# Local attention over 32 tokens on one core: the output product moved to the bank of transposed q, and the masks written by eight 64x32 products

## The chip, the cores and the metric

The kernel runs on one core of one Trainium2 chip. The time is device microseconds from the start to the end of one execution, and the figure compared is the median over several executions. One execution was also profiled, instruction by instruction; all rows below are from it. TensorE (PE in the rows, with PEld for its weight loads), VectorE (DVE), ScalarE (ACT), GpSimd (POOL) and SyncE (SP, which issues the DMAs) each run their own list of instructions in order and wait for each other through semaphores.

## The reference

Four blocks run one after another over 4 sequences of 1,024 tokens with 128 channels: a latent attention, a stack of six layers with local attention over 32 tokens, a gated recurrence, and two layers of local attention over 64 tokens. The change is in the stack of six. Per layer, with 16 heads of 64 channels:

```python
q, k, v = split(shift_token(x) @ Wqkv)
q, k = rotary(l2norm(q)), rotary(l2norm(k))
# windows of 32 tokens; each query sees its own and the previous window
sim  = einsum('bhwie,bhwje->bhwij', bq, bk2) * 8
sim  = where((i < j) | (i > j + 32) | (j == -1), -max, sim)
out  = einsum('bhwij,bhwje->bhwie', softmax(sim), bv2)
x    = x + out.reshape(b, n, 1024) @ Wo
```

A feed-forward block with its norm follows in each layer.

## The kernel before

The class `Banded` does the local attention of one layer. Its work is cut into 64 units: 32 tiles of 128 tokens (8 for each sequence), and for each tile two groups `g` of 8 heads. Six layers make 384 units. For each unit TensorE does eight pieces of work, and one iteration of its written-out list has pieces of several units, in this order:

- `pe_qk(i+1)` (L974): q and k of the next unit, four instructions of 512 columns.
- `pe_scores(i-1)`: first two products with the identity write the masks into banks 5 and 6 (L997, bf16, 256 columns each), then the scores are added onto them (L1007). The scores are 64x32 products: a half `p` of the rows (64 channels of one head of a pair) by a block `b` of 32 queries, so eight places in the array; there are 64 instructions.
- `pe_project_out(i-3)` (L1054): the product with Wo, eight instructions into `p_wo`, 128 columns of bank 2.
- `pe_transpose_weights(i-2)` (L1016): four transposes of the softmax weights into bank 7.
- `pe_v(i)` (L1027): v of a unit into bank 2, eight instructions on two halves of the array's columns.
- `pe_values(i-2)` (L1045): weights times v into the second halves of banks 5 and 6.
- `pe_transpose(i)` (L984): q into bank 3 and k into bank 4, eight transposes.

Bank 2 therefore serves two uses in turn. `pe_project_out` waits until v has been copied out of it (`s_v_copied`), and `pe_v` waits until the output has been read from it and added to x (`s_output_added`, VectorE's L1181).

The other engines, per unit: VectorE takes the maxima of the scores (L1158), subtracts them (L1163), adds the output (L1181), multiplies q and k of the next unit by the rotary tables (L1139, L1143), sums squares (L1151) and sums the weights (L1169, L1172), in this order. ScalarE copies the transposed weights (L1110), takes the exponential (L1104), copies the values' product out (L1127), copies q and k out of banks 3 and 4 (L1095, L1099) and v out of bank 2 (L1117), stages the next tile on every second unit (L1067, L1069), makes the first guess of the norm (L1084, L1088) and squares q and k (L1078). GpSimd adds the rotary parts (L1209), clamps (L1186), divides the weights (L1220), refines the norm (L1192 to L1202) and normalises (L1215). SyncE moves v by 32 tokens with six DMAs for each unit.

`done(eng, sem, n)` makes an engine wait until unit `n` has passed the step that raises `sem`. The mask table `mask_p` holds, for each of the 128 rows, 64 columns for each tile `t` of a sequence. For `t` above 0 a row's mask depends only on its place in the block of 32 and on whether the block is even or odd; in the first tile of a sequence (`t` = 0) the first block also has no previous window.

Of the kernel before, what the change touches and what calls it, by code (L numbers as in the profile page):

```python
# [13 lines left out]
P = 128  # L14
# [6 lines left out]
HD = 64  # L21
GH = 8
GW = GH * HD
# [846 lines left out]
class Banded:  # L870
# [61 lines left out]
    def phase(self, sp_work=None):  # L932
        nc, m, s, att = self.m.nc, self.m, self, self.att
        U, G, NT, NB = self.U, self.G, self.NT, self.BLOCKS
        UNITS = SEQS * TILES * G
        H2 = HD // 2
        SHIFTS = 16 * 6
        ps = m.psum
        p_qk, p_v, p_qt, p_kt, p_et = ps[:, 0:2, :], ps[:, 2, :], ps[:, 3, :], ps[:, 4, :], ps[:, 7, :]
        p_wo = ps[:, 2, 0:P]  # L940
        p_s = ps[:, 5:7, 0:GW // 2].rearrange("p b (c t) -> p b c t", t=HD)

        def flat(ap):
# [2 lines left out]
        def split(n):  # L946

            return n // G, n % G

        def done(eng, sem, n):  # L950

            if n >= 0:
                eng.wait_ge(sem, n + 1)
# [6 lines left out]
        def k_place(tile, g, block):  # L960

            b = (tile * NB + block) % (NT * NB)
            return 1024 * g + 512 * (b % 2) + 128 * (b // 2)
# [13 lines left out]
        def pe_transpose(pe, n):  # L977
            done(pe, s.s_normalised, n)

            done(pe, s.s_q_copied, n - 1)  # L980
            done(pe, s.s_k_copied, n - 1)
            for side, bank in ((0, p_qt), (1, p_kt)):
                for c in range(4):
                    mm = nc.tensor.transpose(bank[:, c * P:(c + 1) * P], s.qkr[:, n % 2, side, c * P:(c + 1) * P], m.ident[:, :])  # L984
            mm.then_inc(s.s_transposed, 1)

        def pe_scores(pe, n):

            tile, g = split(n)
            done(pe, s.s_less_maxima, n - 1)  # L990
            done(pe, s.s_output_copied, n - 2)

            done(pe, s.s_q_copied, n)
            done(pe, s.s_k_copied, n)
            t = tile % TILES
            for p in range(2):
                nc.tensor.matmul(ps[:, 5 + p, 0:GW // 2], m.ident_bf[:, :], att.mask_p[:, t:t + 1, :].to_broadcast([P, 4, HD]),  # L997
                                 start=True, stop=True, skip_group_check=True)
            for c in range(4):
                for b in range(NB):  # L1000
                    even, odd = (b, b - 1) if b % 2 == 0 else (b - 1, b)
                    at, to = k_place(tile, g, even), k_place(tile, g, odd)
                    step = to - at
                    for p in range(2):
                        rows = slice(HD * p, HD * (p + 1))
                        keys = s.kt[rows, at + 32 * c:at + 32 * c + 2 * step].rearrange("p (s x) -> p s x", s=2)[:, :, 0:32]
                        mm = nc.tensor.matmul(ps[32 * b:32 * (b + 1), 5 + p, HD * c:HD * (c + 1)], s.qt[rows, c, 32 * b:32 * (b + 1)], keys,  # L1007
                                              start=False, stop=True, skip_group_check=True)
            mm.then_inc(s.s_scores, 1)
# [9 lines left out]
        def pe_v(pe, n):  # L1019
            tile, g = split(n)  # L1020

            done(pe, s.s_v_copied, n - 1)
            done(pe, s.s_output_added, n - 3)
            for b in range(2):
                for p in range(2):
                    at = (2 * G + g) * GW + p * GW // 2
                    mm = nc.tensor.matmul(ps[HD * p:HD * (p + 1), 2, b * GW // 2:(b + 1) * GW // 2], s.h[:, tile % NT, HD * b:HD * (b + 1)],  # L1027
                                          att.wqkv[:, at:at + GW // 2], start=True, stop=True, skip_group_check=True)
            mm.then_inc(s.s_v_projected, 1)
# [18 lines left out]
        def pe_project_out(pe, n):  # L1048
            done(pe, s.s_output_copied, n)

            done(pe, s.s_v_copied, min(n + 2, UNITS - 1))
            done(pe, s.s_output_added, n - 1)
            for c in range(4):
                mm = nc.tensor.matmul(p_wo, att.wo[:, 4 * split(n)[1] + c, :], s.ot[:, c, :], start=c == 0, stop=True, skip_group_check=True)  # L1054
            mm.then_inc(s.s_output_projected, 1)
# [184 lines left out]
        with nc.Block() as block:  # L1240
# [9 lines left out]
            @block.tensor  # L1250
            def _(pe):
                for i in range(-1, UNITS + 3):
                    unit(pe_qk, pe, i + 1)
                    unit(pe_scores, pe, i - 1)
                    unit(pe_project_out, pe, i - 3)
                    unit(pe_transpose_weights, pe, i - 2)
                    unit(pe_v, pe, i)
                    unit(pe_values, pe, i - 2)
                    unit(pe_transpose, pe, i)
# [37 lines left out]
class Mla:  # L1297
# [10 lines left out]
    UNITS = SEQS * MLA_HEADS // HB  # L1308
# [930 lines left out]
```

## Time and profile before

| what | value |
|---|---|
| median of 3 executions | 6276.74 us (6269.03 to 6283.18) |
| the profiled execution | 6272.9 us, of which the span from first to last instruction is 6271.1 us |
| TensorE busy | 5260.9 us, 84% |
| VectorE, ScalarE, GpSimd busy | 3982.3, 3658.2, 3077.1 us |

A busy share is an average over all blocks. What a change inside the units is worth is read from the order of events within one unit, since 384 units follow one another at an even pace.

### The profile page before, as it was taken

What the parts mean: (1) busy time and instruction counts of PE and PEld (TensorE: products, weight loads), DVE (VectorE), ACT (ScalarE), POOL (GpSimd) and SP (SyncE); (2) the same over time, 40 slices, a digit from 0 to 9 for tenths busy, and PEclk for the clock granted to TensorE, in tenths of its full rate; (3) what the DMA queues carried; (4) which work ended last, traced back from release to release, by engine and by line L of the source; (5) the groups of instructions that cost most, each with busy time, mean ns of one, the idle gap of its engine ahead of it and who ended that gap; (6) DMA issues with size and microseconds to landing.
All of it is one profiled execution on the core that took longest, in us unless ns stands there. A gap on an engine that the chain in (4) does not pass through costs nothing. (4 is left out here: it accounts for less than half of the span.)

```text
span 6271.1 us, 192261 instructions
## 1 busy us (share of the span) xinstructions
PE 5260.9 (84%) x75418; PEld 3202.1 (51%) x75418; DVE 3982.3 (64%) x5953; ACT 3658.2 (58%) x8150; POOL 3077.1 (49%) x3879
## 2 busy tenths in 40 slices
PE   3888799978998899789987999799985568888887
PEld 1333366636664566546663666366642126644663
DVE  3777577737774577557754777377743548866884
ACT  2666577736774577547764777377742336654663
POOL 0000277717773577447762777177720016644660
PEclk7899899999999999999999999899997789999998
DMA  2000111101110111101110111011100000000000
GB/s 89 26 24 20 35 35 35 36 24 33 35 35 28 28 36 36 36 21 35 36 31 26 36 35 35 21 35 35 36 25 6 0 23 0 0 7 3 0 0 21
DMA packets 151831, 165.82 MB, mean 26 GB/s; under 512 B 47167, under 2 KB 116828, under 8 KB 149468
## 3 DMA queue, kind: packets, MB, share of 16 engines
q1 hardware_dynamic: 151004, 154.43, 9.1%
q8 instruction: 564, 9.24, 0.6%
q14 instruction: 263, 2.15, 0.1%
HBM read 45.07 MB, written 8.39 MB: 9 GB/s over the span
## 5 line engine op out<-in xcount | busy, mean ns | idle before, releaser
L1209 POOL TENSOR_TENSOR arena<-arena 128x1024 f32<-128x1024 f32 x384 | 906.4, 2360 | 786.6 <-issue 415.1
L1127 ACT ACTIVATE arena<-psum 64x256 f32<-64x256 f32 x1536 | 580.3, 378 | 559.9 <-PE psum L1045 546.6
L1158 DVE TENSOR_REDUCE att_mx<-psum 128x8 f32<-128x512 f32 x384 | 265.4, 691 | 875.7 <-PE psum L1007 875.7
L974 PE MATMUL psum<-arena 128*128 128x512 f32 x1536 | 747.9, 610 | 83.6 <-ACT arena L1072 60.2
L1215 POOL TENSOR_TENSOR arena<-arena,att_rinv 128x1024 f32<-128x1024 f32 x384 | 730.6, 1903 | 30.0
L261 POOL COPY xres<-xa 128x512 f32<-128x512 f32 x32 | 19.4, 613 | 1163.2 <-ACT xa L188 1163.2
L314 PE MATMUL psum<-hn,ffn_w 128*114 (+3 forms) x972 | 450.7, 615 | 118.5 <-ACT L332 118.5
L1027 PE MATMUL psum<-arena 128*64 128x256 f32 x3072 | 419.0, 390 | 137.5 <-DVE xb L1181 137.5
L1139 DVE TENSOR_TENSOR arena<-psum,arena 128x1024 f32<-128x1024 f32 x384 | 466.1, 1214 | 101.5 <-ACT arena L1078 101.5
L1143 DVE TENSOR_TENSOR arena<-psum,arena 128x512 f32<-128x512 f32 x768 | 490.1, 679 | 0.0
L1054 PE MATMUL psum<-arena 128*128 128x128 f32 x3072 | 458.6, 294 | 19.9 <-ACT arena L1127 19.9
L1045 PEld LDWEIGHTS psum<-arena 64*64 64x64 f32 x24576 | 394.5, 135 | 157.5 <-issue 157.5
L1674 DVE TENSOR_REDUCE arena<-psum 128x1 f32<-128x512 f32 (+3 forms) x768 | 380.4, 551 | 136.5 <-PE psum L1577 110.2
L1151 DVE TENSOR_REDUCE att_ssq<-arena 128x16 f32<-128x1024 f32 x384 | 463.4, 1207 | 0.0
L1045 PE MATMUL psum<-arena 64*64 64x32 f32 x24576 | 436.6, 220 | 10.3 <-issue 9.3
L984 PE MATMUL psum<-ident,arena 128*128 128x128 f32 x3072 | 420.6, 280 | 21.8 <-POOL arena L1215 21.8
L1110 ACT ACTIVATE arena<-psum 128x512 f32<-128x512 f32 x384 | 229.3, 597 | 346.2 <-PE psum L1016 346.2
L1220 POOL TENSOR_TENSOR arena<-arena,att_rden 128x512 f32<-128x512 f32 x384 | 400.3, 1042 | 56.0 <-DVE att_rden L1172 56.0
L974 PEld LDWEIGHTS psum<-arena 128*128 128x128 f32 x1536 | 269.1, 195 | 289.4 <-issue 223.8
L1650 ACT ACTIVATE arena<-psum 128x512 f32<-128x512 f32 (+3 forms) x768 | 322.8, 494 | 155.4 <-PE psum L1628 92.2
L1054 PEld LDWEIGHTS psum<-arena 128*128 128x128 f32 x3072 | 383.7, 196 | 55.6 <-ACT arena L1127 21.2
L1078 ACT ACTIVATE arena<-psum 128x1024 f32<-128x1024 f32 x384 | 386.3, 1006 | 15.0 <-PE psum L974 15.0
(215 smaller groups left out, 11431.1 us busy)
## 6 DMA issues: line engine op xcount, KB each, us to landing
arena<-arena SPq DMA_DIRECT2D x768, 64.0 KB
arena<-arena SPq DMA_DIRECT2D x1536, 32.0 KB
arena<-parts SPq DMA_DIRECT2D x384, 32.0 KB
arena<-in_L_wqkv SPq DMA_DIRECT2D x7, 1536.0 KB, 6.5
parts<-arena SPq DMA_DIRECT2D x16, 384.0 KB, 2.9
arena<-in_L_wo SPq DMA_DIRECT2D x7, 512.0 KB, 7.2
arena<-in_rope_L SPq DMA_DIRECT2D x2, 1408.0 KB, 6.1
ffn_w<-in_L_w SPq DMA_DIRECT2D x8, 341.0 KB
```

Of the source, the lines that this page charges most:

```text
L314: nc.tensor.matmul(bank[0:HC[c], c, :], s.w1[:, off[which] + HO[c]:off[which] + HO[c] + HC[c]], m.hn[:, at], start=True, stop=True, skip_g ...
L974: mm = nc.tensor.matmul(ps[:, side, :], s.h[:, tile % NT, :], att.wqkv[:, at:at + GW], start=True, stop=True, skip_group_check=True)
L984: mm = nc.tensor.transpose(bank[:, c * P:(c + 1) * P], s.qkr[:, n % 2, side, c * P:(c + 1) * P], m.ident[:, :])
L1027: mm = nc.tensor.matmul(ps[HD * p:HD * (p + 1), 2, b * GW // 2:(b + 1) * GW // 2], s.h[:, tile % NT, HD * b:HD * (b + 1)], att.wqkv[:, at: ...
L1045: mm = nc.tensor.matmul(ps[out, 5 + p, at:at + 32], v, s.et[rows, c, 32 * b:32 * (b + 1)], start=True, stop=True, skip_group_check=True)
L1054: mm = nc.tensor.matmul(p_wo, att.wo[:, 4 * split(n)[1] + c, :], s.ot[:, c, :], start=c == 0, stop=True, skip_group_check=True)
L1127: ins = nc.scalar.activation(dst, src, ACT.Copy)
L1139: nc.vector.tensor_tensor(s.cos[:, :, :].rearrange("p a (h d) -> p a h d", d=HD), src, tabs[:, :, 0, :].unsqueeze(2).to_broadcast([P, 2, G ...
L1143: ins = nc.vector.tensor_tensor(to[:, :, :, a * H2:(a + 1) * H2], src[:, :, :, (1 - a) * H2:(2 - a) * H2], tabs[:, :, 1, a * H2:(a + 1) * ...
L1151: nc.vector.reduce_sum(s.ssq[:, :], s.sq[:, :].rearrange("p (h d) -> p h d", d=HD), AX_X).then_inc(s.s_squares_summed, 1)
L1209: nc.gpsimd.tensor_tensor(flat(s.qkr[:, n % 2, :, :]), flat(s.cos[:, :, :]), flat(s.sin[:, :, :]), ALU.add).then_inc(s.s_rotated, 1)
L1215: nc.gpsimd.tensor_tensor(qk, qk, s.rinv[:, :].unsqueeze(2).to_broadcast([P, 2 * GH, HD]), ALU.mult).then_inc(s.s_normalised, 1)
```

## The change

The output product `p_wo` moves from bank 2 to the first 128 columns of bank 3, the bank of transposed q. With it the waits move: `pe_v` no longer waits for `s_output_added`; `pe_transpose`, which writes bank 3 next, does; and `pe_project_out` waits for q having been copied out of bank 3 in place of v having been copied out of bank 2.

For tiles with `t` above 0, the two mask products over the whole array are replaced by eight, one for each half of the rows and block of 32 queries, in the same places of the array as the scores. Each takes a 64x32 part of the identity and the 64 mask rows of its half. Tiles with `t` = 0 keep the two large products.

```diff
-        p_wo = ps[:, 2, 0:P]
+        p_wo = ps[:, 3, 0:P]
...
         def pe_transpose(pe, n):
             done(pe, s.s_normalised, n)
...
             done(pe, s.s_k_copied, n - 1)
+            done(pe, s.s_output_added, n - 3)
...
         def pe_scores(pe, n):
...
             for p in range(2):
-                nc.tensor.matmul(ps[:, 5 + p, 0:GW // 2], m.ident_bf[:, :], att.mask_p[:, t:t + 1, :].to_broadcast([P, 4, HD]),
-                                 start=True, stop=True, skip_group_check=True)
+                rows = slice(HD * p, HD * (p + 1))
+                if t:
+                    for b in range(NB):
+                        pick = HD * p + 32 * (b % 2)
+                        nc.tensor.matmul(ps[32 * b:32 * (b + 1), 5 + p, 0:GW // 2], m.ident_bf[rows, pick:pick + 32],
+                                         att.mask_p[rows, t:t + 1, :].to_broadcast([HD, 4, HD]), start=True, stop=True, skip_group_check=True)
+                else:
+                    nc.tensor.matmul(ps[:, 5 + p, 0:GW // 2], m.ident_bf[:, :], att.mask_p[:, t:t + 1, :].to_broadcast([P, 4, HD]),
+                                     start=True, stop=True, skip_group_check=True)
...
         def pe_v(pe, n):
...
             done(pe, s.s_v_copied, n - 1)
-            done(pe, s.s_output_added, n - 3)
...
         def pe_project_out(pe, n):
             done(pe, s.s_output_copied, n)
 
-            done(pe, s.s_v_copied, min(n + 2, UNITS - 1))
+            done(pe, s.s_q_copied, min(n + 2, UNITS - 1))
             done(pe, s.s_output_added, n - 1)
```

## Rows read from the trace of the kernel before

**Rows 1.** The profile's page: span, and busy time by engine with instruction counts.
```profile
span 6271.1 us, 192261 instructions
PE 5260.9 (84%) x75418; PEld 3202.1 (51%) x75418; DVE 3982.3 (64%) x5953; ACT 3658.2 (58%) x8150; POOL 3077.1 (49%) x3879
```

**Rows 2.** Windows over the six layers' units: busy us by engine, clock, DMA.
```profile
core 0: us, PE busy (x) PEld busy (x) DVE busy (x) ACT busy (x) POOL busy (x), PEclk, DMA share, GB/s
763.00:1281.00 518.00, 476.02 (x10257) 332.68 (x10255) 365.88 (x566) 362.67 (x878) 397.91 (x502) 1.00 0.14 35
...
sum 3107.00, PE 2855.81 PEld 1995.21 DVE 2194.25 ACT 2175.93 POOL 2389.14; mean PE 475.97 PEld 332.53 DVE 365.71 ACT 362.65 POOL 398.19
```

**Rows 3.** Waits of TensorE, whole span: total us, times, longest.
```profile
PE psum L1027 <- DVE xb L1181: 137.5, 365, 0.4
...
PE psum L997 <- ACT arena L1099: 89.6, 366, 1.9
```

**Rows 4.** Timeline of TensorE over one unit: start, duration, instructions, idle before.
```profile
2511.24 0.38 PE L997 MATMUL psum<-att_mask_prior,ident_bf 128*128 128x256 bf16 x2 [0.19 <-ACT arena L1099]
2511.55 0.86 PE L1007 MATMUL psum<-arena 64*32 64x64 f32 x64
2512.34 1.16 PE L1054 MATMUL psum<-arena 128*128 128x128 f32 x8
2513.34 0.60 PE L1016 MATMUL psum<-ident,arena 128*128 128x128 f32 x4
2514.32 1.08 PE L1027 MATMUL psum<-arena 128*64 128x256 f32 x8 [0.38 <-DVE xb L1181]
2515.33 1.14 PE L1045 MATMUL psum<-arena 64*64 64x32 f32 x64
2516.39 1.09 PE L984 MATMUL psum<-ident,arena 128*128 128x128 f32 x8
2517.32 1.88 PE L974 MATMUL psum<-arena 128*128 128x512 f32 x4
2519.39 0.38 PE L997 MATMUL psum<-att_mask_prior,ident_bf 128*128 128x256 bf16 x2 [0.19 <-ACT arena L1099]
```

**Rows 5.** Timeline of VectorE in the same unit.
```profile
2513.28 0.69 DVE L1163 TENSOR_TENSOR arena<-psum,att_mx 128x512 f32<-128x512 f32 x1
2513.89 0.28 DVE L1181 TENSOR_TENSOR xb<-psum,xa 128x128 f32<-128x128 f32 x1
...
2515.22 1.27 DVE L1143 TENSOR_TENSOR arena<-psum,arena 128x512 f32<-128x512 f32 x2
```

**Rows 6.** Timeline of ScalarE in the same unit and the next.
```profile
2513.97 0.60 ACT L1110 ACTIVATE arena<-psum 128x512 f32<-128x512 f32 x1 [1.13 <-PE psum L1016]
...
2516.53 1.54 ACT L1127 ACTIVATE arena<-psum 64x256 f32<-64x256 f32 x4 [1.44 <-PE psum L1045]
...
2518.59 0.66 ACT L1099 ACTIVATE arena<-psum 128x256 f32<-128x256 f32 x2
...
2522.12 0.60 ACT L1110 ACTIVATE arena<-psum 128x512 f32<-128x512 f32 x1 [0.50 <-PE psum L1016]
```

**Rows 7.** Timeline of TensorE in the third unit of the first layer.
```profile
771.78 0.66 PE L1016 MATMUL psum<-ident,arena 128*128 128x128 f32 x4 [0.76 <-POOL arena L1220]
772.37 1.08 PE L1027 MATMUL psum<-arena 128*64 128x256 f32 x8
...
774.84 0.33 PE L984 MATMUL psum<-ident,arena 128*128 128x128 f32 x1 [0.32 <-POOL arena L1215]
```

**Rows 8.** Groups by line: busy us, mean ns of one, idle before.
```profile
L1007 PE MATMUL psum<-arena 64*32 64x64 f32 x24576 | 330.6, 224 | 0.0
...
L997 PE MATMUL psum<-att_mask_prior,ident_bf 128*128 128x256 bf16 x768 | 145.6, 270 | 89.6 <-ACT arena L1099 89.6
```

**Rows 9.** Timeline of GpSimd: normalising, third unit, then two steady units.
```profile
772.88 1.90 POOL L1215 TENSOR_TENSOR arena<-arena,att_rinv 128x1024 f32<-128x1024 f32 x1
...
2513.32 1.90 POOL L1215 TENSOR_TENSOR arena<-arena,att_rinv 128x1024 f32<-128x1024 f32 x1
...
2521.99 1.90 POOL L1215 TENSOR_TENSOR arena<-arena,att_rinv 128x1024 f32<-128x1024 f32 x1
```

## The prediction

> **What bounds the kernel now.** I read the page first, then windows over the six layers, then TensorE's waits, and last one unit of the steady state engine by engine. On the page TensorE is the busiest engine with 84% of a span of 6271.1 us [rows 1]. That is an average, so I went to the stage that is changed: six stretches of 518 us (the last 517), one for each layer, make 3107 us, about half the span, and TensorE is busy in 2856 us of them, 92%, while GpSimd, the next, has 77% and VectorE 71%; the granted clock is at the upper level, 2.4 GHz [rows 2]. Two waits of TensorE there stand out by their count: 365 times `pe_v` (L1027) waits for VectorE to add the output to x, 137.5 us in all, and 366 times the masks (L997) wait for ScalarE's copy of k, 89.6 us [rows 3]. The change removes the first and leaves the second.
>
> The timeline of a steady unit shows what sets the pace. Masks start at 2511.24 and again at 2519.39, so a unit takes 8.15 us [rows 4]. From the masks TensorE goes through scores, output product, transposes of the weights, then stands 0.38 us before v; the values begin at 2515.33, 4.09 us after the masks [rows 4]. VectorE's add ends at 2514.17 (2513.89 plus 0.28), behind the subtraction of the maxima; v follows 0.15 us later [rows 4, 5]. When the values are done, ScalarE copies them out from 2516.53, then q and k until 2519.25, and the next masks start 0.14 us after that [rows 4, 6]. So the loop is: masks, scores, output product, transposes, v, values on TensorE, then ScalarE's copies, then masks again. Whatever is cut between masks and values shortens the unit, until another loop is longer. TensorE's transposes and qk run beside ScalarE's copies and have the 0.19 us to spare that the masks wait [rows 4].
>
> **Part one: the output product's bank.** It adds no instruction; it moves waits. v need no longer wait for the add. What it then costs is in the trace: in the third unit of a layer, before there is an output, v starts 0.07 us before the modelled end of the weights' transposes (771.78 plus 0.66 is 772.44; v at 772.37) [rows 7]. In the steady unit it starts 0.38 us after that end (2513.34 plus 0.60 is 2513.94) [rows 4]. The gain is thus not the 0.38 us of the wait alone but 0.45 us a unit, 365 times [rows 3]: 164 us.
>
> The moved waits. `pe_transpose` now waits for the add: that ends at 2514.17, and the transposes would start at 2516.39 less 0.45, 2515.94, so the wait costs nothing and has 1.8 us of cover; behind it on TensorE is only qk, which ScalarE's squares need [rows 4, 5]. `pe_project_out` waits for q of unit i-1, for which the scores in front of it have already waited: nothing. SyncE's list and its DMAs stay as they are.
>
> What could be late next, now that the second half of the unit comes earlier? The values need the copied weights: ScalarE ends that at 2514.57, the values would start at 2514.88, 0.31 us of room [rows 4, 6]. qk needs the rotary products: VectorE ends at 2516.49, qk would start at 2516.87, 0.38 us of room [rows 4, 5]. The transposes need the normalised q and k, and here the room is nearly gone, which I work out after the masks.
>
> **Part two: the masks.** For 56 of a layer's 64 units (`t` above 0), 336 in all, two products become eight. Before, the scores start 0.31 us after the first mask (2511.24 to 2511.55) [rows 4]. Of this the two products take 0.11 us each in the array (0.38 together, less 0.27 for one) [rows 4, 8], and 0.09 us is left over between the large products and the small ones of the scores. After, each of the eight has the same 256 columns, so the same 0.11 us, but in eight places of the array, those of the scores. The score instructions start 0.010 us apart (0.86 less 0.224, over 63) [rows 4, 8]; at that pace the eighth mask starts at 0.07 us. The first score then follows the first mask in its place at 0.11 us and the eighth at 0.18, which is where the pace of 0.010 would put it anyway. I take 0.12 us to the first score, so 0.19 us is gained: 336 times, 64 us.
>
> The bounds, since no row shows 64x32 products in bf16. Good end: the scores are held by nothing but the starts of eight masks, 0.08 us, a gain of 0.23 us. Bad end: the eight run one after another at 0.11 us each, 0.88 us in place of 0.31, a loss of 0.57 us. I stay near the good end because the score row itself is of this kind: 64 instructions of 64 columns, twice the columns of qk's four of 512, take 0.86 us where qk takes 1.88 [rows 4], so products in different places do overlap, more than four deep. A middle case is that the 12 added instructions (6 loads, 6 products) eat the gain because the scores are limited by their issue; then it is about 0.
>
> The Trainium skill has a rule against this change: "TensorE: Matmul & The Clock Gate", Part 3 on packing small matmuls, says that a weight load overlaps products in flight only where its row group differs. The masks are written four in a row for the same half of the rows. The trace speaks against the rule: v's eight instructions all use the same 128 rows and have 2,048 columns like qk's four, yet take 1.08 us where qk takes 1.88 [rows 4], so they do overlap. By the rule the change would come out at the 6237 us of the fourth rival below instead of the sum.
>
> **The sum.** 0.45 plus 0.19 is 0.64, so a unit of 7.51 us. 164 plus 64 is 228 us off the profiled execution's own 6272.9 us: 6045 us. The median of the runs is 3.8 us above the profiled one, so I give 6049 us as the median to expect. About 0.2% is what a measurement of this kernel can tell from no change, and this is 3.6%.
>
> Does another loop forbid 7.51? GpSimd's normalising ends at 2523.89 in a unit in which ScalarE also stages a tile [rows 9]; TensorE's transposes follow such an end by 0.06 us (772.88 plus 1.90 is 774.78, transposes at 774.84) [rows 7, 9]. They would start at 2516.39 plus 7.51, 2523.90, so they come 0.05 us late. The 0.19 us that TensorE waits before the masks covers that [rows 4]; beyond 0.19 it would lengthen the unit. That loop runs through two units, so the 0.14 us of cover that is left lets each unit fall by another 0.07 us, to about 7.4 us, and no further. In the other units normalising ends at 2515.22, 1.17 us ahead of the transposes [rows 4, 9], but it starts from VectorE's work behind the scores, and the 0.45 us cut and the shorter unit use most of that. ScalarE's idle time ahead of the weights' copy falls from 0.50 to 0.31 us in the units with a staged tile [rows 6]. So everything just fits.
>
> **The rivals.**
> - Only the bank gains. The masks come out even, since what overlap gives the added instructions take. For it: the score pace of 0.010 us may be an issue pace. Against: TensorE stands still ahead of the masks and can have the next instructions ready. Time: 6272.9 less 164 plus 3.8, 6113 us.
> - A new wait replaces part of the old. The transposes wait for GpSimd's normalising by more than the 0.19 us that is covered, and the unit stays at about 7.65 us. For it: the 0.05 us above, and that all of GpSimd's times vary a little. Against: the cover. Time: 0.50 us times 366, 183 us off, 6094 us.
> - It gains more: masks at the good end and some of the score pace too, down to the unit of 7.4 us. 0.45 times 365 plus 0.29 times 336 is 262 us off, 6015 us.
> - The masks overlap only between the two halves of the rows. The first four start 0.11 us apart, the fifth with the fourth, the eighth at 0.67 us; the first score comes 0.37 us later than before. 336 times 0.37 is 124 us back: 6237 us.
> - Slower than before. The eight mask products do not overlap at all and cost 0.88 us: 336 times 0.57 is 192 us back, 6272.9 less 164 plus 192 plus 3.8, 6305 us. It decides from 0.10 us a product: 164 over 336 is 0.49 us, plus the 0.31 of before is 0.80 for eight. The score row speaks against it.
> - That the change does not do what it says: the wait of v is one on the add in 365 of 384 units and nothing else is seen behind it, so I give this no case of its own.
>
> **How the numbers follow.** Forecast 0.60 (its own range 6020 to 6080 us), only the bank 0.17, a new wait 0.13, more gain 0.03, row halves 0.02, no overlap 0.05. The range 6012 to 6120 us takes in the first four, with their spread, and leaves out the last two. Faster by over 0.2% is the first five, 0.95; of the last case's 0.05 a partial overlap that ends within 0.2% gets 0.01, slower 0.04.
>
> **What would show it.** Right: no wait of L1027 on L1181; v starts at the modelled end of the weights' transposes; first score 0.11 to 0.15 us after the first mask; masks 7.5 us apart; a short wait of L984 for L1215 may show up. Wrong in part two: scores 0.3 us or more after the first mask, or masks starting 0.1 us apart. Wrong in part one: v waits for something else, or L997 follows L974 without waiting for ScalarE, which means that transposes and qk have become the path.

## The result and the profile after

The changed kernel takes 6045.83 us in the median (6042.44 to 6048.73, 4 runs), where the kernel before took 6278.65 us beside it. The ratio is 0.9631, with a 95% interval from 0.9614 to 0.9648: 3.7% faster. The forecast was 6049 us.

The page of the changed kernel: the span is 225 us shorter and TensorE's share is up. Its 4,032 instructions more (2,016 products, 2,016 loads) are 12 for each of 336 units.

```profile
span 6045.8 us, 196293 instructions
...
PE 5180.8 (86%) x77434; PEld 3176.5 (53%) x77434; DVE 3982.2 (66%) x5953; ACT 3674.3 (61%) x8150; POOL 3081.5 (51%) x3879
```

Windows over the six layers of the changed kernel, as in [rows 2], now 480 us each. TensorE is busy in 96% of them, against 92% before, and the clock is the same, at 2.4 GHz:

```profile
core 0: us, PE busy (x) PEld busy (x) DVE busy (x) ACT busy (x) POOL busy (x), PEclk, DMA share, GB/s
...
2637.00:3117.00 480.00, 460.58 (x10525) 327.06 (x10521) 365.65 (x566) 365.75 (x880) 399.08 (x502) 0.99 0.16 38
...
sum 2880.00, PE 2770.78 PEld 1967.14 DVE 2187.13 ACT 2193.06 POOL 2388.30; mean PE 461.80 PEld 327.86 DVE 364.52 ACT 365.51 POOL 398.05
```

TensorE's waits in the changed kernel. v is L1034 here, the output's add L1188, the small masks L1002, ScalarE's copy of k L1106. The 365 waits of v for the add [rows 3] have no successor: L1034 is not in the list at all. The masks' wait for k is listed 205 times for the small masks and 18 times for the large ones (L1005), where it was 366. The list leaves out idle time under 0.15 us; in the units that it does not list TensorE's pause has become shorter, 0.12 us in the median, because the transposes and qk ahead of it come a little later. ScalarE still sets the start of the masks: they follow the end of its copy of k by 0.14 us in the median, as before, and in the unit shown below too (2432.65 plus 0.66 is 2433.31, masks at 2433.45). A wait of the transposes (L985) for GpSimd's normalising (L1222) stands in the list with 25 us.

```profile
PE psum L1002 <- ACT arena L1106: 59.5, 205, 1.9
...
PE psum L985 <- POOL arena L1222: 25.2, 32, 2.5
...
PE psum L1005 <- ACT arena L1106: 3.4, 18, 0.2
```

```profile
2432.65 0.66 ACT L1106 ACTIVATE arena<-psum 128x256 f32<-128x256 f32 x2
```

The unit itself, TensorE in the changed kernel, to be held against [rows 4]:

```profile
2433.45 0.30 PE L1002 MATMUL psum<-att_mask_prior,ident_bf 64*32 64x256 bf16 x8
2433.56 0.85 PE L1015 MATMUL psum<-arena 64*32 64x64 f32 x64
2434.36 1.14 PE L1061 MATMUL psum<-arena 128*128 128x128 f32 x8
2435.34 0.60 PE L1024 MATMUL psum<-ident,arena 128*128 128x128 f32 x4
2435.87 1.08 PE L1034 MATMUL psum<-arena 128*64 128x256 f32 x8
2436.88 1.14 PE L1052 MATMUL psum<-arena 64*64 64x32 f32 x64
2437.95 1.09 PE L985 MATMUL psum<-ident,arena 128*128 128x128 f32 x8
2438.88 1.88 PE L974 MATMUL psum<-arena 128*128 128x512 f32 x4
2440.95 0.30 PE L1002 MATMUL psum<-att_mask_prior,ident_bf 64*32 64x256 bf16 x8 [0.19 <-ACT arena L1106]
```

Masks to masks is 7.50 us where it was 8.15. v starts 0.07 us ahead of the modelled end of the transposes (2435.34 plus 0.60 is 2435.94, v at 2435.87), as in the third unit of a layer before [rows 7]. The scores start 0.11 us after the first mask, where it was 0.31. Values to masks, where nothing was changed, is 4.07 us, and was 4.06.

### The profile page after: what moved, and what is told of

Same layout as the page of the kernel before. It is cut to its first block and busy times, and to the rows that moved or that the text cites. A ratio compares the mean times of both kernels' runs of the same rounds, so it can differ in the third digit from the quotient of the medians.

```text
span 6045.8 us, 196293 instructions
## 1 busy us (share of the span) xinstructions
PE 5180.8 (86%) x77434; PEld 3176.5 (53%) x77434; DVE 3982.2 (66%) x5953; ACT 3674.3 (61%) x8150; POOL 3081.5 (51%) x3879
## 5 line engine op out<-in xcount | busy, mean ns | idle before, releaser
L1222 POOL TENSOR_TENSOR arena<-arena,att_rinv 128x1024 f32<-128x1024 f32 x384 | 731.5, 1905 | 30.1
L985 PE MATMUL psum<-ident,arena 128*128 128x128 f32 x3072 | 421.9, 281 | 25.6 <-POOL arena L1222 25.2
L1034 PE MATMUL psum<-arena 128*64 128x256 f32 x3072 | 418.1, 393 | 0.0
```

Of the source, the lines that this page charges most:

```text
L1222: nc.gpsimd.tensor_tensor(qk, qk, s.rinv[:, :].unsqueeze(2).to_broadcast([P, 2 * GH, HD]), ALU.mult).then_inc(s.s_normalised, 1)
```

## The experiments

**The bank alone, and the masks alone.** The first has the new `p_wo` and its waits with the large masks; the second the old `p_wo` with the small masks.

```diff
 # bank alone, against the kernel before
-p_wo = ps[:, 2, 0:P]
+p_wo = ps[:, 3, 0:P]
 # and the waits of pe_transpose, pe_v and pe_project_out as in the change
```

> The output product in bank 3 with its moved waits; masks as before. Theory (the wait on the add cost 0.45 us a unit on the loop that sets the pace): a unit of 8.15 less 0.45, 7.70 us, 164 us off, a median near 6113 us; v starts 0.20 us after the last transpose of the weights, the scores still 0.31 us after the first mask. Rival (the two edits only help together, since another loop holds the unit): less than 100 us off.

Measured: 6120.48 us against 6279.47 us, ratio 0.9745 (0.9727 to 0.9763), 159 us off. The unit, masks to masks, takes 7.70 us as forecast (worked out over its units), with v right behind the transposes. TensorE in that kernel:

```profile
2432.75 0.38 PE L998 MATMUL psum<-att_mask_prior,ident_bf 128*128 128x256 bf16 x2 [0.18 <-ACT arena L1099]
2433.06 0.86 PE L1008 MATMUL psum<-arena 64*32 64x64 f32 x64
...
2434.84 0.60 PE L1017 MATMUL psum<-ident,arena 128*128 128x128 f32 x4
2435.37 1.08 PE L1027 MATMUL psum<-arena 128*64 128x256 f32 x8
```

```diff
 # masks alone, against the kernel before
-two products with m.ident_bf[:, :]
+if t: eight products with m.ident_bf[rows, pick:pick + 32]
+else: two products with m.ident_bf[:, :]
```

> Eight 64x32 mask products for t above 0; output product and its waits as before, in bank 2. Theory (masks lie on the loop also while v waits for the add, because the add itself follows the scores): 0.21 us off in 336 units, 71 us, a median near 6207 us, with the wait of v unchanged at 0.38 us. Rival (the gain is swallowed by the wait of v): within 15 us of the kernel before.

Measured: 6168.58 us, ratio 0.9824 (0.9808 to 0.9841), 111 us off: more than the theory's 71, and far from the rival's nothing. A unit takes 7.84 us, 0.31 less than before, and the wait of v is 0.27 us, not the 0.38 that was to stay. TensorE there, from masks to masks:

```profile
2447.47 0.30 PE L1001 MATMUL psum<-att_mask_prior,ident_bf 64*32 64x256 bf16 x8 [0.19 <-ACT arena L1106]
2447.58 0.85 PE L1014 MATMUL psum<-arena 64*32 64x64 f32 x64
...
2450.23 1.08 PE L1034 MATMUL psum<-arena 128*64 128x256 f32 x8 [0.27 <-DVE xb L1188]
...
2455.31 0.30 PE L1001 MATMUL psum<-att_mask_prior,ident_bf 64*32 64x256 bf16 x8 [0.19 <-ACT arena L1106]
```

The two parts sum to 270 us, the whole gave 233. The 0.10 us a unit that the masks gain only on their own had to be explained; `shift_late` below does it.

**Where the masks' gain comes from.** Four 64x64 products for the same elements, and the eight issued twice.

```diff
-for b in range(NB):
-    matmul(ps[32 * b:32 * (b + 1), 5 + p, 0:GW // 2], m.ident_bf[rows, pick:pick + 32], ...)
+for b in range(2):
+    matmul(ps[HD * b:HD * (b + 1), 5 + p, 0:GW // 2], m.ident_bf[rows, rows], ...)
```

> The whole change, but the masks for t above 0 as four 64x64 products, two on each half of the rows, that overlap like the eight and cover the same elements. Theory (half of the masks' gain is overlap, the other half that no change of the array's division lies between masks and scores): the scores start 0.20 us after the first mask, not 0.11, about 0.09 us a unit is given back in 336 units, 30 us: a median near 6076 us. Rival (overlap is all of it): 6046 us, scores 0.11 us after the first mask.

Measured: 6091.88 us, ratio 0.9702 (0.9686 to 0.9718), 46 us more than the changed kernel where 30 were forecast. The rival falls; the theory's size was low. The four products start within 0.01 us of each other, so they overlap like the eight, yet the scores follow 0.24 us after the first. Of the 0.20 us that the eight gain at this place, 0.13 is that the array keeps its division (into eight 64x32 places) between masks and scores, and 0.07 is overlap.

```profile
2434.32 0.30 PE L1001 MATMUL psum<-att_mask_prior,ident_bf 64*64 64x256 bf16 x4 [0.19 <-ACT arena L1105]
2434.56 0.86 PE L1014 MATMUL psum<-arena 64*32 64x64 f32 x64
```

The weight loads (PEld) show where the 0.13 us goes. In the changed kernel the loads of the scores begin at 2433.48, 0.03 us after the first mask and while the masks run; behind the four 64x64 masks they begin only with the scores, 0.24 us after the first mask. First the changed kernel, then the four:

```profile
2433.42 0.14 PEld L1002 LDWEIGHTS psum<-att_mask_prior,ident_bf 64*32 64x32 bf16 x8 [0.93 <-issue]
2433.48 0.77 PEld L1015 LDWEIGHTS psum<-arena 64*32 64x32 f32 x64
```

```profile
2434.29 0.14 PEld L1001 LDWEIGHTS psum<-att_mask_prior,ident_bf 64*64 64x64 bf16 x4 [0.98 <-issue]
2434.56 0.70 PEld L1014 LDWEIGHTS psum<-arena 64*32 64x32 f32 x64
```

The Trainium skill says, in "TensorEngine Tiling (Array Packing)", Key Properties, that a change of the tiling mode drains the engine; these rows agree, and the runs put 0.13 us on it.

```diff
-for b in range(NB):
+for b in [*range(NB), *range(NB)]:
```

> The whole change, with each of the eight mask products issued twice (the second writes the same values over the first), so 16. Theory (a mask costs the 0.11 us that its 256 columns take in its place of the array, not its issue): the scores start 0.21 us after the first mask, 0.107 us a unit more, 36 us: a median near 6082 us. Rival (cost by issue, 0.003 us between mask starts): 8 us more, 6054 us.

Measured: 6104.65 us, ratio 0.9722 (0.9706 to 0.9739), 59 us more than the changed kernel. A unit takes 7.64 us, 0.14 more, and the scores start 0.22 us after the first mask. So a mask costs the 0.11 us of its columns in its place, as forecast, and the issue rival falls; another 0.03 us lies within the scores, and some units are longer still.

```profile
2430.84 0.43 PE L1002 MATMUL psum<-att_mask_prior,ident_bf 64*32 64x256 bf16 x16 [0.19 <-ACT arena L1106]
2431.06 0.88 PE L1015 MATMUL psum<-arena 64*32 64x64 f32 x64
...
2438.48 0.43 PE L1002 MATMUL psum<-att_mask_prior,ident_bf 64*32 64x256 bf16 x16 [0.19 <-ACT arena L1106]
```

**The moved wait.** VectorE's order of work is changed, so that the add ends later.

```diff
 dve_maxima(i - 1)
-dve_add(i - 3)
 dve_rope(i + 1), first step (L1146)
+dve_add(i - 3)
 dve_rope(i + 1), second step (L1150)
```

> The whole change, and VectorE adds the output between the two rotary steps (L1146 and L1150 of the changed kernel) in place of ahead of both, so that the add ends 1.1 us later and the rotary work at the same time as before. Theory (the wait that was moved to the transposes has over 1.5 us of cover): no change from the changed kernel, a median near 6046 us, unit 7.5 us. Rival (the wait on the add is on the path in its new place too): up to 1.1 us a unit, 6046 plus up to 420 us.

Measured: 6050.62 us, ratio 0.9636 (0.9621 to 0.9651), the same as the changed kernel's. A delay of 1.1 us costs nothing; the theory holds.

```diff
 dve_maxima(i - 1)
-dve_add(i - 3)
 dve_rope(i + 1), both steps
+dve_add(i - 3)
```

> The whole change, and VectorE adds the output behind both rotary steps, 2.3 us later than in the changed kernel. Theory (cover is 1.8 us; from there on the loop scores, VectorE, add, transposes, qk, masks sets the pace): worked out from the rows of the changed kernel, 4.84 us from the scores' start to the end of the add, 0.15 to the transposes, 0.93 to qk, 2.01 to the masks, 0.11 to the scores: a unit of 8.04 us, 0.54 us more, some 200 us: a median near 6250 us, TensorE's L985 waiting for the add. Rival (transposes have far more room than that): 6046 us.

Measured: 6188.01 us, ratio 0.9863 (0.9845 to 0.988), 142 us more than the changed kernel where 200 were forecast. The transposes wait for the add in 360 units, as forecast. TensorE's waits, and its timeline from the transposes on:

```profile
PE psum L985 <- DVE xb L1188: 217.8, 360, 0.6
```

```profile
2501.78 1.06 PE L985 MATMUL psum<-ident,arena 128*128 128x128 f32 x8 [0.61 <-DVE xb L1188]
2502.68 1.88 PE L974 MATMUL psum<-arena 128*128 128x512 f32 x4
2504.49 0.30 PE L1002 MATMUL psum<-att_mask_prior,ident_bf 64*32 64x256 bf16 x8
```

qk to masks is 1.81 us here, where the sum had 2.01: it had taken qk's modelled end and a gap behind it. With 1.81 the forecast unit is 7.84, and 7.89 was measured. The loop was right, a term was not.

**What the masks still cost.** No mask product; nothing is masked.

```diff
-for p in range(2): ... mask products ...
-matmul(scores, start=False)
+matmul(scores, start=True)
```

> The whole change without any mask product; the scores start their sums themselves, so nothing is masked. It asks what the masks still cost and which loop comes next. Theory (GpSimd's normalising, transposes, qk hold the unit at about 7.4 us): units of 7.42 us, 40 us off the changed kernel, a median near 6006 us, L985 waiting for L1222 in many units. Rival (no other loop is near): the full 0.108 us a unit, and 0.31 us in the 48 units of first tiles, 50 us, 5996 us.

Measured: 5996.6 us, ratio 0.9549 (0.9531 to 0.9568), 49 us less than the changed kernel, and a unit of 7.39 us, 2433.81 to 2441.20 in its trace of TensorE. The theory, by which GpSimd's normalising holds the unit at 7.42 us, falls: the full 0.11 us came off, the rival's time. But the rival's reason, that no other loop is near, falls too. The list of waits has only 28.4 us in 36 units for the transposes' wait for normalising (25.2 in the changed kernel), because most of these waits are under 0.15 us. In the timeline normalising ends at 2438.32 (2436.41 plus 1.91) and the transposes start 0.05 us later, 1.24 us after the values, where 1.07 us is the rule. Worked out over the steady units, the transposes start within 0.07 us of that end in 306 of 348 units, against 161 in the changed kernel and none in the kernel before, and in every second unit they come 0.17 us late. The scores still follow ScalarE's copy of k by 0.14 us in the median, so the old loop still sets the pace, but in every second unit TensorE's pause ahead of them is down from 0.19 to 0.02 us.

```profile
2433.81 0.85 PE L1005 MATMUL psum<-arena 64*32 64x64 f32 x64 [0.19 <-ACT arena L1096]
...
2437.13 1.14 PE L1042 MATMUL psum<-arena 64*64 64x32 f32 x64
2438.37 1.09 PE L985 MATMUL psum<-ident,arena 128*128 128x128 f32 x8
2439.30 1.88 PE L974 MATMUL psum<-arena 128*128 128x512 f32 x4
2441.20 0.85 PE L1005 MATMUL psum<-arena 64*32 64x64 f32 x64
```

```profile
2436.41 1.91 POOL L1212 TENSOR_TENSOR arena<-arena,att_rinv 128x1024 f32<-128x1024 f32 x1
```

**The first tiles too.** Eight products in every unit; the table's slot 0 gets the missing window in rows 64 to 95 as well.

```diff
+prior[64:96, [0, TILES], 32:64] = OFF
-if t: ... eight ...  else: ... two ...
+slot = t or (0 if b == 0 else 1)   # eight, with mask_p[rows, slot:slot + 1, :]
```

> The whole change, with eight products in the first tile of a sequence too: the table's slot 0 gets the mask of a missing window in rows 64 to 95 as well, block 0 takes slot 0 and the other blocks slot 1. Theory (0.21 us in the 48 units that still have large products): 10 us off the changed kernel, a median near 6036 us, those units 7.5 us in place of 7.7. Rival (those units are held by something else): 6046 us.

> The changed kernel as it is, to stand beside the next run on the same chip: 6046 us.

> The variant with eight products in the first tiles too, once more beside the changed kernel. Theory (its units of first tiles fall from 7.70 to 7.49 us, which the first run showed, and nothing else moves): 10 us below the changed kernel, 6036 us. Rival (what the first run also showed, short stretches of the values and of v in some other units, comes with it): the same time as the changed kernel.

Measured: first 6045.13 us, ratio 0.9631 (0.9617 to 0.9646); then, on one chip, 6043.36 us, ratio 0.9631 (0.9618 to 0.9645), beside 6047.3 us, ratio 0.9639 (0.9626 to 0.9652), for the changed kernel. By the medians that is 0.7 and 3.9 us lower, with intervals that overlap: these runs can tell it neither from no difference nor from the 10 us of the theory. In the traces the units of first tiles do fall from 7.70 to 7.49 us, worked out over all of them. In the first run some other units were longer by up to 1.3 us, mostly within the values and v; in the second there were fewer of these. What stretches them is open.

**Why the masks alone gained more.** SyncE's DMAs of v begin only when the unit's scores are done, in the kernel before.

```diff
 def sp_shift(sp, n):
     done(sp, s.s_v_copied, n)
+    done(sp, s.s_scores, n)
```

> The kernel before, with one wait more: SyncE starts the six DMAs of a unit's v only when the scores of that unit are done, 0.8 us later. It asks why the masks alone gained 0.31 us a unit and not 0.21: VectorE gets the scores 0.33 us after the last score product starts in the kernel before and 0.23 us in the kernel with small masks, and in the first SyncE is 0.26 us into issuing a DMA at that moment. Theory (the issue of a DMA holds the signal of the scores back): 0.23 us here too, a unit of 8.05 in place of 8.15 us, 37 us off, a median near 6240 us. Rival (the large masks themselves make the scores end late, or the later DMAs cost something elsewhere): 0.33 us, no change or slower, 6277 us or more.

Measured: 6241.08 us against 6273.14 us, ratio 0.9946 (0.993 to 0.9961), 32 us off by nothing but a wait more; the unit is 8.05 us in the median. First VectorE and SyncE in the kernel before (the scores start at 2511.55 [rows 4], so VectorE's maxima come 1.00 us later):

```profile
2512.55 0.69 DVE L1158 TENSOR_REDUCE att_mx<-psum 128x8 f32<-128x512 f32 x1 [2.26 <-PE psum L1007]
```

```profile
2511.61 0.51 SPq L1231 DMA_DIRECT2D arena<-arena  x1
2512.16 0.95 SPq L1232 DMA_DIRECT2D arena<-arena  x1
```

Then with the later DMAs: TensorE, VectorE, SyncE.

```profile
2441.17 0.86 PE L1007 MATMUL psum<-arena 64*32 64x64 f32 x64
...
2443.82 1.08 PE L1027 MATMUL psum<-arena 128*64 128x256 f32 x8 [0.27 <-DVE xb L1181]
```

```profile
2442.06 0.69 DVE L1158 TENSOR_REDUCE att_mx<-psum 128x8 f32<-128x512 f32 x1 [2.15 <-PE psum L1007]
```

```profile
2442.09 0.51 SPq L1232 DMA_DIRECT2D arena<-arena  x1
```

The maxima follow the scores' start by 0.89 us, 0.11 less, with the same large masks, and the wait of v is 0.27 us as with the small masks alone. So neither the large masks nor VectorE held the scores back: the time at which SyncE issues did.

> The output product in bank 3, large masks, and the later DMAs of the run before. Theory (the earlier signal of the scores is worth something only while v waits for VectorE's add; with the bank moved that is off the loop): VectorE gets the scores 0.1 us sooner and the time stays that of the bank alone, 6120 us, units of 7.70 us. Rival (the signal is on the loop there too): 0.1 us a unit, 38 us less, 6082 us.

Measured: 6118.95 us against 6284.27 us, ratio 0.9747 (0.9726 to 0.9769), where the bank alone had 0.9745. The maxima there come 0.90 us after the scores' start (2440.61 to 2441.51), and it is worth nothing. The two parts do not add up because the early signal pays only while v waits for VectorE.

```profile
2440.61 0.86 PE L1008 MATMUL psum<-arena 64*32 64x64 f32 x64
```

```profile
2441.51 0.69 DVE L1158 TENSOR_REDUCE att_mx<-psum 128x8 f32<-128x512 f32 x1 [1.80 <-PE psum L1008]
```

## Why the prediction was right, point by point

- **What sets the pace.** Right. The cut between masks and values came off the unit in full, 8.15 to 7.50 us, and the stretch from values to masks kept its 4.06 us. Runs that lengthen or shorten the loop at one place (masks twice, no masks, the bank alone) moved the unit by just that. The prediction's sign against part one, masks that follow qk without a wait for ScalarE, seems to be there in the units that the list of waits does not name, but in these too the masks follow ScalarE's copy of k by 0.14 us.
- **Part one, 0.45 us.** Shown by the bank alone: 7.70 us a unit, 159 us against 164. Reading the gain from a unit that had no output yet [rows 7], rather than from the 0.38 us of the wait, was the step that mattered: by the wait alone it would have been 139 us.
- **The moved waits cost nothing.** Shown: an add 1.1 us later is free, one 2.3 us later is not, and the cover of 1.8 us lies between.
- **Part two, 0.19 us.** Slightly low: 0.20 us at the first score (0.11 in place of the 0.12 taken) and 0.01 within the scores. The changed kernel is 75 us below the bank alone, against 64 forecast, where the interval of each median is about 10 us wide to either side. The forecast had named the 0.09 us between large and small products as a rest; the four 64x64 products show that this rest is the larger share, 0.13 us, so keeping the scores' division of the array is worth more than the overlap.
- **The sum.** 228 us forecast, 225 us between the two profiled executions. By the units it would be 0.45 times 365 plus 0.21 times 336, 235 us; the first and last units of each layer, which gain less, and some units that are longer than 7.5 us take the rest.
- **The loop through GpSimd.** The lateness of the transposes is there: 0.07 us in the median of every second unit, where 0.05 us was forecast, and in some units more (0.18 us in the row below), while the median unit, worked out over all, is 7.49 us.

```profile
860.56 1.09 PE L985 MATMUL psum<-ident,arena 128*128 128x128 f32 x8 [0.18 <-POOL arena L1222]
```

  That the unit can fall to about 7.4 us by this loop and no further is neither shown nor refuted: 7.39 us was reached without masks, with the transposes held by GpSimd in every second unit, while the old loop still set the pace. One term of it was too small. The prediction took the cover as the 0.19 us behind qk's modelled end; in `add_after_rope`, where transposes and qk set the pace, the masks follow qk's start by 1.81 us, and in the kernel before by 2.07 us (2517.32 to 2519.39 [rows 4]), so the cover was 0.26 us. The loop would thus let the unit fall somewhat further; how far, no run shows. The bound of the range that rested on it did no harm.
- **The rivals.** Only the bank: out, the masks gave 75 us on top. A new wait in place of the old: out. No overlap, and overlap between the halves only: out. The eight masks, four in a row for the same half of the rows, start within 0.03 us (0.30 for all, 0.27 for one).

The rule on weight loads and row groups in the Trainium skill, "TensorE: Matmul & The Clock Gate", Part 3 on packing small matmuls, is not what this case shows: the four masks on one half of the rows load their weights and run at once.

## What to carry to other kernels

Price a wait by a stretch of the same trace in which it does not occur, not by its idle time: the overlap with the work ahead is lost too. Small products that prepare a bank did best here in the same division of the array as the products that follow, and a bank whose readers were awaited anyway took a second use free, as long as VectorE's add ended within the cover. A list of waits can leave out the short ones, so whether a loop is close is read from the timeline. When two parts of a change, timed alone, do not add up, look for a path that only one of them leaves.

## What the runs showed of the hardware that was not expected

The signal of a finished product can be late because of another engine's DMA issue. Worked out over the units of all fourteen traces: the scores' semaphore is raised 0.23 us after the last score product starts, except where SyncE had begun to issue a DMA some 0.24 to 0.47 us before that moment; then it is 0.32 to 0.33 us, and scatters by 0.02 us. With up to 0.19 us it was 0.23, with single exceptions; with 0.49 us it was 0.23 in the kernel without masks and late in 37 units of `add_after_rope`. Moving the issue behind the signal, in `shift_late`, brings it to 0.23 us. The data that the DMAs move are not the reason: in 258 units of the kernel before no DMA packet was under way between the start of the last score product and the signal, and the signal was late in all of them. By what path the issue holds up the signal, no run here tells.
